# Memory stage: scores with their sign turned, candidate comparisons in two parts, a head's table loaded in the block before the head

## The edit

The first half of the key matrix is stored negated, and the causal mask with the other sign, so that the scores come out negated; their minimum then serves as the exponential's bias and the separate negation goes. The comparison of 16 places with 50 candidates is made for 8 places at a time, and the slots of comparisons, picks and reductions move. All eight heads' tables lie in one array, row numbers get an offset, and the loads of the next head's table are issued in slots 12, 20, 28 and 31 of the last block, the first head's ahead of the loop (in the last round the eighth head's table is loaded, too, and not used from there).

```diff
-C_MAX, C_NEGATE, C_EXP = (5, 6, 7), 7, (8, 8, 9)
+C_MAX, C_EXP = (5, 6, 7), (8, 8, 9)
...
-U_PICK = ((2, 21), (2, 23), (3, 8))
+U_PICK = ((2, 23), (2, 27), (3, 2))
...
-U_MATCH = ((2, 18), (2, 20), (2, 21))
-U_ROW = ((2, 24), (3, 7), (3, 14))
+U_MATCH = ((2, 20), (2, 22), (2, 24), (2, 25), (2, 29), (2, 31))
+U_ROW = ((3, 9), (3, 11), (3, 14))
...
+            for q in range(4):
+                sp.dma_start(table[:, q * NT8:q * NT8 + NT8], d["table"][0][:, q * NT8:q * NT8 + NT8])\
+                    .then_inc(table_in[q], 16)
+
+            def load_table(h, q):
+
+                sp.wait_ge(kv_done, at_block(h, NBLK - 1, 4, 5 + q))
+                sp.sem_inc(held, 1)
+                sp.dma_start(table[:, q * NT8:q * NT8 + NT8], d["table"][h + 1][:, q * NT8:q * NT8 + NT8])\
+                    .then_inc(table_in[q], 16)
...
-                if b == 0 and n == 0:
-                    for q in range(4):
-                        sp.wait_ge(kv_done, at_block(h, 0, 4, 1 + q))
-                        sp.sem_inc(held, 1)
-                        sp.dma_start(table[:, q * NT8:q * NT8 + NT8], d["table"][h][:, q * NT8:q * NT8 + NT8])\
-                            .then_inc(table_in[q], 16)
+                if b == NBLK - 1 and n % NT8 == 4 and n >= NT8:
+                    load_table(h, n // NT8 - 1)
+                if b == NBLK - 1 and n == NT4 - 1:
+                    load_table(h, 3)
...
-                    run(ks[0:C], kvT[0:C, t0:t0 + TOK + 1], ACT.Copy).then_inc(kh_ready, 1)
+                    run(ks[0:C], kvT[0:C, t0:t0 + TOK + 1], ACT.Copy, scale=-1.0).then_inc(kh_ready, 1)
...
                         run(pr[:, c, 0:(c + 1) * CP], score_at[c], ACT.Exp, bias=mx[:, c:c + 1],
-                            accum_out=sm[:, c:c + 1]).then_inc(e_ready, 1)
+                            scale=-1.0, accum_out=sm[:, c:c + 1]).then_inc(e_ready, 1)
...
-                    tt(ks[C:128], full, ks[0:C].bitcast(F32), ALU.subtract).then_inc(k_ready, 1)
+                    stt(ks[C:128], full, -1.0, ks[0:C].bitcast(F32), ALU.mult, ALU.subtract).then_inc(k_ready, 1)
...
-                            scalar=-3e38, op0=ALU.add, op1=ALU.max, accum_out=mx[:, c:c + 1]))
-                if p == C_NEGATE:
+                            scalar=3e38, op0=ALU.add, op1=ALU.min, accum_out=mx[:, c:c + 1]))
+                if p == C_MAX[-1]:
                     sync(3)
-                    step(dve_c, ts(mx[:], mx[:], -1.0, None, ALU.mult))
-                    sync(4)
                     v.sem_inc(max_ready, 1)
...
+                for k in range(2 * UCH):
+                    if (r, n) == U_MATCH[k]:
+                        c, some = k // 2, slice(k % 2 * 8, k % 2 * 8 + 8)
+                        step(dve_l, tt(match[:, c, some], number[:].unsqueeze(1).broadcast_to((UC, 8, NCAND)),
+                                       placed[:, c, some].unsqueeze(2).broadcast_to((UC, 8, NCAND)), ALU.is_equal))
...
-                    step(dve_l, nc.vector.tensor_copy(ids[:, q % 2], row[:]))
+                    step(dve_l, ts(ids[:, q % 2], row[:], float(DENSE * NK * NK), None, ALU.add))
...
-                        g.wait_ge(dve_l, at_unit(h, q, NS, NS + (53, 54, 55)[c]))
+                        g.wait_ge(dve_l, at_unit(h, q, NS, NS + (54, 56, 58)[c]))
```

More of the change, by code:

```diff
@@ L760 @@
 U_FLOAT, U_SUM, U_INVERT, U_SHARE = (2, 17), (2, 17), (2, 18), (2, 18)
-U_MATCH = ((2, 18), (2, 20), (2, 21))
-U_ROW = ((2, 24), (3, 7), (3, 14))
+U_MATCH = ((2, 20), (2, 22), (2, 24), (2, 25), (2, 29), (2, 31))
+U_ROW = ((3, 9), (3, 11), (3, 14))
 U_IDS = (3, 15)
-NS = 6 * 5 + 2 + 9 + 1 + 6 + 4 + 3 + 3 + 1
+NS = 6 * 5 + 2 + 9 + 1 + 6 + 4 + 6 + 3 + 1
 def stage_route(nc, d):
@@ L880, in _ @@
                     sp.wait_ge(taken[k], (h + 1) * QUADS // 2)
-                sp.dma_start(d["table"][h] if h < DENSE else d["lone_rows"].rearrange("(p n) e -> p n e", n=NT4),
+                sp.dma_start(d["table"][h],
                              new[:, h % 2]).then_inc(new_out[h % 2], 16)
@@ L2312, in attend @@
                     act.wait_ge(s_done, at_window(h, k, 1, 1))
-                    run(ks[0:C], ps_s[0:C, 0:TOK + 1], ACT.Copy).then_inc(kh_ready, 1)
+                    run(ks[0:C], ps_s[0:C, 0:TOK + 1], ACT.Copy, scale=-1.0).then_inc(kh_ready, 1)
                 if p == C_HIGH and not alone:
@@ L2387, in _ @@
             tt, ts, stt = nc.vector.tensor_tensor, nc.vector.tensor_scalar, nc.vector.scalar_tensor_tensor
-            NA, NCH = 6 * QUART + 3 * QUART + 4 + 2, CH + 3 + 1 + 1
+            NA, NCH = 6 * QUART + 3 * QUART + 4 + 2, CH + 3 + 1
             pairs = [(c, p) for c in range(QUART) for p in range(2)]
@@ L2614, in unit @@
                 done += 1
+                for k in range(2 * UCH):
[3 more added lines that the diff above has]
+                                       placed[:, c, some].unsqueeze(2).broadcast_to((UC, 8, NCAND)), ALU.is_equal))
                 for c in range(UCH):
-                    if (r, n) == U_MATCH[c]:
-                        step(dve_l, tt(match[:, c], number[:].unsqueeze(1).broadcast_to((UC, TOPK, NCAND)),
-                                       placed[:, c].unsqueeze(2).broadcast_to((UC, TOPK, NCAND)), ALU.is_equal))
                     if (r, n) == U_ROW[c]:
@@ L2622, in unit @@
                         step(dve_l, nc.vector.tensor_reduce(row[:, c], match[:, c], AX.X, ALU.max))
-                done += 2 * UCH
+                done += 3 * UCH
                 if (r, n) == U_IDS:
                     sync(done)
-                    step(dve_l, nc.vector.tensor_copy(ids[:, q % 2], row[:]))
+                    step(dve_l, ts(ids[:, q % 2], row[:], float(DENSE * NK * NK), None, ALU.add))
                 done += 1
@@ L2783 @@
     "h3": (NB, CP, CH, C), "x3T": (C, PADDED), "x3T_halves": (C, 2, TOK + PADDED), "score_w": (HEADS + 1, 2 * C, 2, 2 * NK),
-    "table": (DENSE, 128, NT4, 128), "lone_rows": (NK * NK, 128), "lone_kv": (UT + NB * TOK, 128),
+    "table": (HEADS, 128, NT4, 128), "lone_kv": (UT + NB * TOK, 128),
     "lone_out": (NB + 2, CP, CH, C),
@@ L2807, in program @@
     d["x3T_units"] = d["x3T_halves"][:, :, TOK:TOK + NB * TOK].rearrange("c l (u t) -> u l c t", t=UT)
+    d["lone_rows"] = d["table"].rearrange("h p n e -> (h p n) e")
     d["lone_units"] = d["lone_kv"].rearrange("(q p) e -> q p e", p=UC)
@@ L2898, in lay_out @@
     t = np.arange(TOK)
-    out["tri"] = np.where(t[None, None, :] > t.reshape(CH, CP).T[:, :, None], np.float32(HIDDEN), np.float32(0))
+    out["tri"] = np.where(t[None, None, :] > t.reshape(CH, CP).T[:, :, None], np.float32(-HIDDEN), np.float32(0))
     return {k: np.ascontiguousarray(v) for k, v in out.items()}
```

## The program it belongs to

```python
def _L1_ffn_ref(x, Wq_pk, pk_keys, Wq, keys_table, values_table, Wo):
    ...
    sim = jnp.einsum('pbnhd,pkhd->pbnhk', q, pk_keys)
    scores, idx = jax.lax.top_k(sim, PK_TOPK)
    index = (idx0[..., :, None] + idx1[..., None, :]).reshape(b, n, HEADS, 256)
    score = (scores[0][..., :, None] + scores[1][..., None, :]).reshape(b, n, HEADS, 256)
    final_scores, pk_idx = jax.lax.top_k(score, FINAL_TOPK)
    final_indices = jnp.take_along_axis(index, pk_idx, axis=-1)
    final_scores = jax.nn.softmax(final_scores, axis=-1)
    ...
    k = jnp.einsum('bnhk,bnhkd->bnhd', kv_scores, keys_table[ind])
    v = jnp.einsum('bnhk,bnhkd->bnhd', kv_scores, values_table[ind])
    sim = jnp.einsum('bihd,bjhd->bhij', q, k)
    sim = jnp.where(causal, sim, neg)
    attn = jax.nn.softmax(sim, axis=-1)
    out = jnp.einsum('bhij,bjhd->bhid', attn, v)
    return out.transpose(0, 2, 1, 3).reshape(b, n, HEADS * DIM) @ Wo
```

## The kernel as it stood

| | |
|---|---|
| median of 3 runs | 7123.63 us (7123.36 to 7132.01) |
| the profiled execution | 7129.62 us, its span 7127.8 us |
| busy share of the span | PE 87%, VectorE (DVE) 74%, ScalarE (ACT) 60%, GpSimd (POOL) 38% |
| the chain that ended last | PE 56%, DVE 10%, issue 7%, ACT 4% |
| first and last product of the memory stage | 1598.2 us, 7014.5 us |
| table loads before and in the loop | 28, the first at 1593.1 us, the last at 6241.0 us |

### One profiled run, no edit

How to read it: one execution, slowest core, us unless ns; L and a number is a source line. 1 busy time by engine, 2 the same in 40 slices (tenths; PEclk the granted TensorE clock), 3 DMA queues, 4 the chain that set the end, 5 groups by cost and what they waited for, 6 DMA issues and landing times.

```text
span 7127.8 us, 117034 instructions
## 1 busy us (share of the span) xinstructions
PE 6192.3 (87%) x26443; PEld 3692.7 (52%) x26443; DVE 5246.5 (74%) x19261; ACT 4279.4 (60%) x9500; POOL 2717.3 (38%) x3936
## 2 busy tenths in 40 slices
PE   6364990739999999999999999999999999999996
PEld 5252550525555555555555555555555555555554
DVE  3722544638888888888888888878888888888884
ACT  2211440426767677666767677767766676767774
POOL 0144007333434344443434343444444343434343
PEclk7566995869999999999999999999999999999996
DMA  6484433442222222222222222222222222222223
GB/s 204 99 281 121 132 113 68 99 121 56 58 54 67 73 59 59 60 72 54 64 61 68 60 60 54 61 76 62 59 59 73 54 60 61 67 65 58 56 60 77
DMA packets 457031, 563.85 MB, mean 79 GB/s; under 512 B 182995, under 2 KB 412616, under 8 KB 454243
## 3 DMA queue, kind: packets, MB, share of 16 engines
q1 hardware_dynamic: 396099, 455.12, 23.7%
q0 software_dynamic: 60192, 100.66, 5.9%
HBM read 348.01 MB, written 80.41 MB: 60 GB/s over the span
## 4 chain that ended last, share of the span: by engine, by line
PE 56%; DVE 10%; issue 7%; ACT 4%; DMA 1%; DVEq 0%; SPq 0%; ACTq 0%; POOL 0%
PE mem_ps_kv L2164 36%; PE mem_ps_z L2153 9%; DVE mem_wt L2473 4%; PE mem_ps_c L2239 3%; ACT mem_ex L2305 3%; PE mem_ps_c L2224 1%; PE mem_ps_c L2231 1%; PE mem_ps_s L2214 1%; DVE mem_mx L2529 1%; DVE mem_ps_s L2524 1%; PE mem_ps_s L2231 1%; PE mem_ps_s L2224 1%; DVE mem_ps_c L2524 1%; PE mem_ps_a L2184 1%; DVE mem_match L2617 1%
## 5 line engine op out<-in xcount | busy, mean ns | idle before, releaser
L2164 PE MATMUL mem_ps_kv<-mem_wt,mem_table 128*128 128x488 f32 x8064 | 4051.4, 584 | 202.5 <-DVE mem_wt L2473 186.1
L2305 ACT ACTIVATE mem_ex<-mem_ps_z,mem_lift 128x488 f32<-128x488 f32 x4032 | 2670.6, 665 | 902.6 <-PE mem_ps_z L2153 817.1
L2473 DVE SCALAR_TENSOR_TENSOR mem_wt<-mem_ps_z,mem_ex 128x488 f32<-128x488 f32 x4032 | 2650.4, 658 | 626.2 <-ACT mem_ex L2305 573.4
L2153 PE MATMUL mem_ps_z<-mem_Zc,mem_pick 128*128 128x488 f32 x4034 | 2725.8, 676 | 33.1 <-DVE mem_kvT L2677 18.2
L2164 PEld LDWEIGHTS mem_ps_kv<-mem_wt,mem_table 128*128 128x128 f32 x8064 | 1446.0, 189 | 1214.3 <-DVE mem_wt L2473 820.4
L2733 POOL DMA_INDIRECT mem_fetch<-lone_rows,mem_ids x1362 | 1332.1, 978 | 491.2 <-issue 418.0
L2153 PEld LDWEIGHTS mem_ps_z<-mem_Zc,mem_pick 128*128 128x128 f32 x4034 | 767.7, 190 | 668.8 <-issue 668.8
L2694 POOL TENSOR_TENSOR mem_cand<-mem_lists 122x64 f32<-122x64 f32 x635 | 131.3, 239 | 1718.1 <-DVEq L2416 1718.1
L2351 ACT ACTIVATE mem_fetch<-mem_fetch,mem_share 104x128 f32<-104x128 f32 x1376 | 543.2, 396 | 0.0
L2709 POOL TENSOR_TENSOR mem_S<-mem_S,mem_cut 122x256 f32<-122x256 f32 x127 | 77.8, 613 | 782.5 <-DVEq L2448 782.5
L2239 PEld LDWEIGHTS mem_ps_c<-mem_vv,mem_PT 91*91 91x91 f32 x3132 | 301.4, 164 | 125.7 <-issue 125.7
(11 more groups left out here) (371 smaller groups left out, 8341.2 us busy)
## 6 DMA issues: line engine op xcount, KB each, us to landing
mem_xc<-x3T_halves SPq DMA_DIRECT2D x522, 136.5 KB
mem_Zc<-mem_Zh SPq DMA_DIRECT2D x508, 122.0 KB
mem_Zc<-mem_Zl SPq DMA_DIRECT2D x508, 122.0 KB
mem_xb<-x3T_halves SPq DMA_DIRECT2D x252, 122.0 KB
moe_w<-w SPq DMA_DIRECT2D x42, 704.0 KB
mem_fetch<-lone_rows,mem_ids POOLq DMA_INDIRECT x1362
tok_patches<-in_patches SPq DMA_DIRECT2D x32, 588.0 KB, 6.9
route_raw<-in_tableT SPq DMA_DIRECT2D x8, 2048.0 KB, 14.3
```

Of the source, the lines that this page charges most:

```text
L2153: mm(ps_z[(b * NT4 + n) % RING][:, 0:BLK], pick[:, n % NT8], Zc[:, b % 2, n // NT8], start=True, stop=True).then_inc(z_done, 1)
L2164: last = mm(ps_kv[b % 2][:, 0:BLK], table[:, n], wt[:, (b * NT4 + n) % RING], start=n == 0, stop=n == NT4 - 1)
L2305: run(ex[:, k], ps_z[k][:, 0:BLK], ACT.Exp, bias=lift[:, 0:1]).then_inc(ex_ready, 1)
L2473: stt(wt[:, k], ps_z[k][:, 0:BLK], 0.0, ex[:, k], ALU.is_ge, ALU.mult).then_inc(wt_ready, 1)
```

## Measured

The kernel now needs 1.8% less time.

The changed kernel takes 7001.31 us (6999.46 to 7002.98, four runs), the kernel before 7126.72 us beside it: a ratio of 0.9823 [0.9806, 0.984], some 126 us less. The prediction had 7069 us and a range of 7035 to 7105 us.

A forecast was written before the change was run, and what follows sets the result against it. The prediction took the memory stage to be bound by TensorE, with hardly any slack in the loop behind it. From 7123.6 us it took 40 (negation) and 15 (halved comparisons): about 7069 us, range 7035 to 7105.

The forecast's parts named there:

- The loop through ScalarE and VectorE has hardly any slack: Memory stage: each slot's product pair waits for VectorE's weighting, that for ScalarE's exponential; only TensorE's idle, some 150 us, is winnable.
- The negation is worth half: Between last score comparison and two waiting parties: of 71.9 us VectorE time and 8.4 us idle, about half, 40 us, won.
- Halved comparisons are worth 15 us: Comparison with candidates' numbers: halves a little over 0.5 us each instead of a 1338 ns block delay weightings less; 15 us.
- The moved reductions: no gain: VectorE's reductions (982 ns) only move to slots that hold other selections: no gain.
- The table loads: 0, at most a few us: Head boundary: TensorE lost 10.9 us in six waits on issue, none for a table; earlier loading wins 0 to few us.
- The other way out: Halves and reductions in occupied slots delay weightings, SyncE's later turn delays next head's loads: about 7145 us; slower, chance 0.06.

## Review

### Why the prediction was right on the sign and wrong on the size

(The loop's 126 blocks, 18 for each of seven heads, have 32 slots each, with one pair of table products per slot; a slot's gain is added up over the blocks.) The main cause of the measured outcome is the negation of the score maxima. Removed alone it took the kernel from 7130.3 to 7052.3 us, 78 of the change's 126 us. About 45 us of its price was its own length behind the last score comparison, with ScalarE waiting for it; about 41 us was that VectorE was held there until GpSimd's additions and picks ended, some 13 of them in blocks where the subtraction behind the negation was held as well. Other places of the loop lose some 7 us of this again.

- *The loop through ScalarE and VectorE has hardly any slack, and TensorE's waiting is all that can be won, some 150 us.* The mechanism was right: TensorE's work stayed, and its waits for VectorE's weighting fell from 186.1 to 51.4 us. The size was low: beside TensorE's busy time the memory stage left 202 us before and 71 us after.
- *The negation is worth half of its 80 us of busy time and idle before it, 40 us.* This is the term that failed most, by 38 us. The mean of 296 ns was taken as the price of the instruction. It was a mixture: 165 ns where GpSimd stood still, up to 924 ns beside a GpSimd operation. And half was counted as hidden, but removing the negation gave 78 us, nearly the whole 80: from 1800 to 6890 us ScalarE waited for 230 of the 237 negations. What the waiting is worth two runs show: with GpSimd kept out of slot 7 of each block (where VectorE makes the last score comparison and the negation), and no work removed, the kernel gained 37 us; with the negation put back but awaited by nobody, the changed kernel lost only 10 us, though 28 of the negations in slot 23 were still held for 703 to 721 ns. That it is ScalarE's wait, and not also VectorE's own for the negation's end, stays open: both went together.
- *Halved comparisons are worth 15 us.* Near, but in part by luck: halved comparisons with the moved picks and reductions gave 21 us alone, as the rest of larger gains and losses. Slots 18 and 21 gave 49.5 us and slot 7 gave 36 us, while slots 9 to 12 took 24 us and slots 23 to 25 took 32 us. The mean of 1338 ns hid the same thing as the negation's: 984 ns for the first of three, 2002 ns for the third beside GpSimd's pick (its multiplication of an earlier comparison's result). Halving itself is worth 16 us: so much slower were whole comparisons in the new slots. With the negation still there, the pick that moved to slot 23 held it for 821 to 829 ns. The three parts together gave 1.77%, singly 1.11, 0.35 and 0.24%; the difference is within the intervals.
- *The moved reductions: no gain.* Right once the negation is gone: slots 7 to 12 take 954 us in the changed kernel and 953 us with the negation removed alone. Slots 9 to 12 became 35.6 us longer, 10.1 of which the removed negation brings about alone, but slot 7, which the reduction and a pick left, became shorter by about as much as they add.
- *The table loads: 0, at most a few us, since no product waits for a table.* Wrong by 16 us: with the loads moved alone the kernel took 7114.0 us. The step that failed was to look only for a wait on the table, and at the 10.9 us of waits on issue. Those fell by 3 us only, but the six turns from head to head from 73.1 to 59.3 us, as the first slots behind a turn were slow before, too (granted clock 0.57 at the turn looked at, 1.00 with the loads moved). In the last 4 us of the head looked at, the DMA engines' share fell from 0.88 to 0.12; that the turn waits for its own transfers behind the loads is argued, not shown.
- *The other way out, halves and reductions in occupied slots and a late SyncE:* the slots that took comparisons and reductions did lose (slots 23 to 25 of the blocks with comparisons 11 us, slots 9 to 12 what is said above), but by less than the rest gained. The next head's loads came earlier, not later, and the six turns took 60.2 us in place of 73.1 us.

Added up, 38, 6 and 16 us of missing gain are 60 of the 68 us between forecast and time. The other 8 us are within the scatter of the kernel before (7123 to 7139 us over all its runs); whether the parts give more together is not shown.

### What to carry to other kernels

A tiny instruction whose mean is far above its median, beside another engine's work on the same memory, is a wait that the wait lists do not show: it counts as busy. Look at shortest, median and longest, slot by slot, before a mean is used as a price: 296 and 285 ns were the means of the negation in two kernels that held it in different places, in one where its result was awaited and in the other where it was not. Here such a hold cost most where the result was awaited, and next to nothing in most places where nobody waited; only where the instruction behind it was held for over 1 us as well did it cost as much without anybody waiting. One can take the result off the path (turn a sign further up, release the waiting engine first), or let the other engine start a slot later.

### What the runs showed of the hardware

GpSimd's tensor operations held three kinds of VectorE instructions to their end. A negation of 91x3 elements took 924 ns where the pick beside it ended 895 ns after its start, and 320 ns where an addition ended 294 ns after it, against 165 ns undisturbed; all 98 that began beside such an operation in slot 7 (where VectorE makes the last score comparison and the negation) ended 22 to 30 ns after it. A comparison of 104x800 took 2002 ns where the pick ended 1155 ns after its start, 847 ns ahead of its own end, against 984 ns undisturbed; the subtraction of 104x48 took 1045 ns, and 208 ns once GpSimd began later. Not held beside GpSimd were the weighting, which reads one operand from PSUM (658 to 659 ns on the mean in every trace), and the reductions of 104x800 (966 to 987 ns in all eight traces, half of them beside a GpSimd operation in seven). The Trainium skill, "SBUF — State Buffer", section "Who interferes with whom", says that the two engines share a pair of ports as a lock: whichever of them issues first has it for the whole instruction, which concerns VectorE's one-source operations in their two-port mode and, against a GpSimd instruction that reads SBUF, those with two inputs in SBUF, but never a `tensor_reduce` on trn2. The durations just given agree with that rule; in which mode the negation ran, no trace here shows.

The idle at the turn of the loop was shorter when the table loads did not lie just ahead of it: slot 31, the last product to the next head's first, took 3.96 us on the mean of six turns where the loads lay ahead of it (DMA share 0.88 at the turn looked at), and 2.75 us with the loads moved (0.12). The first slot of the next head took between 1.47 and 2.84 us in the one case, with a granted clock of 0.57 (mostly the lower of its two levels, 1.2 and 2.4 GHz) over the 4 us after the idle at the turn looked at, in which TensorE was busy for 1.70 of 4.00 us. In the other it took 1.47 us at each of the six turns, and at the turn looked at TensorE was busy for 2.81 of 4.00 us and the clock stayed at 1.00.
